# Attention biases moved into the weights' last row and to POOL, and unread full-array products in the rounds

### What does this kernel compute?

```python
def _L0_attn_ref(x, W_attn, b_attn, W_proj, b_proj):      # 16 heads of 8
    qkv = x @ W_attn + b_attn
    q, k, v = ...                                          # split by head
    att = einsum('bhtd,bhsd->bhts', q, k) / sqrt(D) + alibi_causal_mask
    y = einsum('bhts,bhsd->bhtd', softmax(att), v)
    return y @ W_proj + b_proj

def _L1_attn_ref(x, Wqkv, bqkv, Wout, bout):               # window of 64
    qkv = x @ Wqkv.T + bqkv
    scores = einsum('bhncd,bhnld->bhncl', qc, kb) / sqrt(d)
    attn = softmax(where(band, scores, -inf))
    o = einsum('bhncl,bhnld->bhncd', attn, vb)
    return o @ Wout.T + bout

x = x + 0.5 * ffn0(layernorm(x));  x = x + attn0(layernorm(x));  x = x + 0.5 * ffn0(layernorm(x))
x = x + 0.5 * ffn1(layernorm(x));  x = x + attn1(layernorm(x));  x = x + 0.5 * ffn1(layernorm(x))
```

### Which lines change?

The normalised rows have their last column set to 1, and the last contraction row of the query/key and value weights is replaced by the bias, after the old last row has been subtracted from the other rows (as the feed-forward of F1 did already). With this the bias products of queries, keys and values fall away; in A0 a product with `addw` is left, which adds the position terms. The projection bias is added to the residual by POOL. From the third round of a sequence on, TensorE also runs 2 (A0) or 3 (A1) products of 128 x 128 x 224 per round, into columns of PSUM that nobody reads.

```diff
+FILL = {"A0": 2, "A1": 3}
...
-        valid = sb("valid", [P, SEQ + 2 * PAD])
...
-        addf = [x.rearrange("p (s c) -> p s c", s=2) for x in (big[:, 2048:3072], stage[:, 0:1024])]
+        lastf = [x.rearrange("p (s c) -> p s c", s=2) for x in (big[:, 2048:3072], stage[:, 0:1024])]
+        addf = v2[:, 0:2].rearrange("p e q c -> p e (q c)")
...
+            def values_less_last():
+
+                pool.wait_ge(ld["a0"], 16 * len(LOADS["a0"]))
+                for a in range(2):
+                    pool.tensor_tensor(wv[a][:], wv[a][:], lv[a][:], ALU.subtract).then_inc(setup["wv"], 1)
...
                     def step(item):
-                        now, far = item(0), item(3)
+                        now, nxt, far = item(0), item(1), item(3)
+                        if nxt:
+
+                            i, _ = nxt
+                            pool.wait_ge(s["xn"], 2 * (i + 1))
+                            xs = X[:, bass.ds(i * 2, 2), :]
+                            pool.tensor_tensor(xs, xs, bp[a][:].unsqueeze(1).broadcast_to([P, 2, P]),
+                                               ALU.add).then_inc(s["xb"], 1)
...
+                dve.tensor_tensor(wqkf, wqkf, lastf[a], ALU.subtract).then_inc(setup["wsc"], 1)
+                dve.wait_ge(setup["wsc"], 2 * attn.index(n) + 1)
                 dve.tensor_scalar(wqkf[:, 0, :], wqkf[:, 0, :], HD ** -0.5, None, ALU.mult).then_inc(setup["wsc"], 1)
-                dve.tensor_scalar(addf[a][0:2, 0, :], addf[a][0:2, 0, :], HD ** -0.5, None, ALU.mult)\
-                   .then_inc(setup["asc"], 1)
...
-                dve.wait_ge(setup["ah"], attn.index(n) + 1)
-                dve.scalar_tensor_tensor(out=addw[:], in0=addw[:].bitcast(F32), scalar=cols[:, 3:4], in1=addf[a],
-                                         op0=ALU.mult, op1=ALU.add).then_inc(setup["al"], 1)
...
+                    dve.memset(xn[:, 0:4, P - 1:P], 1.0)
...
-                            dve.tensor_scalar(xn[:, 2 * par + t, 0:P], tile_of(X, i * 2 + t), mv[:, t, 0:1],
+                            dve.tensor_scalar(xn[:, 2 * par + t, 0:P - 1], X[:, bass.ds(i * 2 + t, 1), 0:P - 1]
+                                              .rearrange("p a c -> p (a c)"), mv[:, t, 0:1],
                                               rstd[:, t:t + 1], ALU.subtract, ALU.mult).then_inc(s["xn"], 1)
...
                                 dve.wait_ge(s["pj"], i + 1)
+                                dve.wait_ge(s["xb"], i + 1)
...
-                            mm3(o, wqkh[:, side, w], wqkl[:, side, w], xTh[:, 0:SEQ], xTl[:, 0:SEQ], stop=False)
-                            ins = pe.matmul(o, addw[:, side, w], addx[:], start=False, stop=True)
+                            ins = mm3(o, wqkh[:, side, w], wqkl[:, side, w], xTh[:, 0:SEQ], xTl[:, 0:SEQ],
+                                      stop=not causal)
+                            if causal:
+                                ins = pe.matmul(o, addw[:, side, w], addx[:], start=False, stop=True)
...
+                    def fill():
+
+                        for _ in range(FILL[kind]):
+                            pe.matmul(PS[:, 7, 2 * H * (HD + 1):], identb[:],
+                                      masksb[:].rearrange("p a c -> p (a c)")[:, 0:512 - 2 * H * (HD + 1)],
+                                      start=True, stop=True)
...
-                                pe.matmul(o, xTp[:, lo:lo + P], wv[a][:], start=True, stop=False)
-                                ins = pe.matmul(o, valid[:, lo:lo + P], bv[a][:], start=False, stop=True)
+                                ins = pe.matmul(o, xTp[:, lo:lo + P], wv[a][:], start=True, stop=True)
...
                         for r in range(NR):
+                            if now and r >= 2:
+                                fill()
                             if nxt:
                                 scores_open(*nxt, r)
...
-                                    pe.matmul(o, attT[:, t, :], wp[a][:], start=True, stop=False)
-                                    ins = pe.matmul(o, ones1[:], bp[a][:], start=False, stop=True)
+                                    ins = pe.matmul(o, attT[:, t, :], wp[a][:], start=True, stop=True)
```

More of the change, by code:

```diff
@@ L114, in macaron @@
         wv = [sb(f"wv{a}", [P, P]) for a in range(2)]
-        bv = [sb(f"bv{a}", [P, P]) for a in range(2)]
+        lv = [sb(f"lv{a}", [P, P]) for a in range(2)]
         wp = [sb(f"wp{a}", [P, P]) for a in range(2)]
@@ L234, in tile_of @@
             return x[:, bass.ds(i, 1), :].rearrange("p a c -> p (a c)")
-        ld = {n: sem("ld_" + n) for n in ("x0", "x", "begin", "const", "w1a", "w1b", "f0", "a0", "wqk", "addx", "addw", "f1", "stage0", "stage1", "last", "zero")}
+        ld = {n: sem("ld_" + n) for n in ("x0", "x", "begin", "const", "w1a", "w1b", "f0", "a0", "wqk", "lqk", "addx", "addw", "f1", "stage0", "stage1", "last", "zero")}
         LOADS = {
@@ L239, in macaron @@
             "const": [(masks, "c_masks"), (tri, "c_tri"), (k128, "c_k128"),
-                      (cols, "c_cols"), (ids, "c_ids"), (rest, "c_rest"), (valid, "c_valid"), (small, "c_small")],
+                      (cols, "c_cols"), (ids, "c_ids"), (rest, "c_rest"), (small, "c_small")],
             "f0": [(b1, "b1_0"), (w2, "w2_0"), (b2, "b2_0")],
-            "a0": [(wv[0], "wv_0"), (bv[0], "bv_0"), (wp[0], "wp_0"), (bp[0], "bp_0"),
-                   (wv[1], "wv_1"), (bv[1], "bv_1"), (wp[1], "wp_1"), (bp[1], "bp_1")],
+            "a0": [(wv[0], "wv_0"), (lv[0], "lv_0"), (wp[0], "wp_0"), (bp[0], "bp_0"),
+                   (wv[1], "wv_1"), (lv[1], "lv_1"), (wp[1], "wp_1"), (bp[1], "bp_1")],
             "f1": [(v2, "w2_1"), (b2_all, "b2_1"), (router_w, "router_w"), (router_last, "router_last")],
@@ L262, in macaron @@
             "F0": "ln dln rstd xn0 xn tr xt xh xl0 xl lgt dch dlg ex cwt cwts yb up sg h dn acc",
[2 rows of a table removed]
-            "F1": "ln dln rstd one xn tr xt lgt dch oh cnt ntT incl sl ohT eidp eid scat idld unused idf xld0 xld1 trx xh xl up sg h trh hT dn y idt put0 put1 back acc",
+            "S": "wsc wh wl ah pads wv",
+            "A": "ln dln rstd xn xb tr xt xh xl qk hi qk16 v vs s mt mx mn qm st pf pl vl pv at atT atS pj acc rec",
+            "F1": "ln dln rstd xn tr xt lgt dch oh cnt ntT incl sl ohT eidp eid scat idld unused idf xld0 xld1 trx xh xl up sg h trh hT dn y idt put0 put1 back acc",
         }
@@ L359, in _ @@
                 sp.dma_start(wqkf, d["wqk_0"]).then_inc(ld["wqk"], 16)
-                sp.dma_start(addf[0], d["add_0"]).then_inc(ld["addw"], 16)
-            load("a0", "f1")
+                sp.dma_start(lastf[0], d["lqk_0"]).then_inc(ld["lqk"], 16)
+                sp.dma_start(addf, d["add_0"]).then_inc(ld["addw"], 16)
+            load("a0")
             sp.wait_ge(s_w1h, 2)
@@ L390, in _ @@
                     load_second(n)
+                if n == 0:
+                    sp.wait_ge(setup["ah"], 1)
+                    for dst, src in LOADS["f1"]:
+                        sp.dma_start(dst[:], d[src]).then_inc(ld["f1"], 16)
                 if n in ready_in and phases[ready_in[n]] == "A1":
@@ L396, in _ @@
                     sp.dma_start(wqkf, d["wqk_1"]).then_inc(ld["wqk"], 16)
-                    sp.dma_start(addf[1], d["add_1"]).then_inc(ld["addw"], 16)
+                    sp.dma_start(lastf[1], d["lqk_1"]).then_inc(ld["lqk"], 16)
                 if kind == "F1":
@@ L418, in _ @@
                 sp.wait_ge(ld["wqk"], 16)
+                sp.wait_ge(ld["lqk"], 16)
                 sp.wait_ge(ld["addw"], 16)
@@ L490, in _ @@
                                 w.step(pool.tensor_scalar(kp, kp, m_one, None, ALU.add))
+                    if n == 0:
+                        values_less_last()
                 elif kind[0] == "A":
+                    a = int(kind[1])
                     NR = len(ROUNDS["causal" if kind == "A0" else "window"])
+                    pool.wait_ge(ld["a0"], 16 * len(LOADS["a0"]))
                     def step(item):
-                        now, far = item(0), item(3)
+                        now, nxt, far = item(0), item(1), item(3)
[5 more added lines that the diff above has]
+                                               ALU.add).then_inc(s["xb"], 1)
                         for r in range(NR):
@@ L517, in _ @@
                     pool.wait_ge(s["sl"], m + 1)
-                    pool.wait_ge(s["one"], m + 1)
                     pool.wait_ge(s["xn"], NT * (m + 1))
@@ L573, in attention_weights @@
             def attention_weights(n):
-                a = int(phases[n][1])
-                act.wait_ge(setup["wsc"], attn.index(n) + 1)
+                act.wait_ge(setup["wsc"], 2 * attn.index(n) + 2)
                 act.activation(wqkh[:], wqkf, ACT.Copy).then_inc(setup["wh"], 1)
-                act.wait_ge(setup["asc"], attn.index(n) + 1)
-                act.activation(addw[:], addf[a], ACT.Copy).then_inc(setup["ah"], 1)
+                if attn.index(n) == 0:
+                    act.wait_ge(ld["addw"], 16)
```

(36 more changed lines are left out.)

### Where does the old version spend its time?

How to read it: one execution, slowest core, us unless ns; L and a number is a source line. 1 busy time by engine, 2 the same in 40 slices (tenths; PEclk the granted TensorE clock), 3 DMA queues, 4 the chain that set the end, 5 groups by cost and what they waited for, 6 DMA issues and landing times.

```text
span 978.8 us, 22061 instructions
## 1 busy us (share of the span) xinstructions
PE 791.4 (81%) x7978; PEld 618.9 (63%) x7979; DVE 513.9 (53%) x1414; ACT 399.0 (41%) x740; POOL 385.1 (39%) x469
## 2 busy tenths in 40 slices
PE   5898979999999699994058874999999997428882
PEld 4777756667676587784037753677777765417772
DVE  4678856678674277776323324645534443303332
ACT  4444316677677254331123321545542543013330
POOL 2345205566567244204614440325423334333442
PEclk9999967899797599995579996869855865558997
DMA  9610000000000100002211101000000000011112
GB/s 338 217 44 23 1 1 2 2 2 0 1 1 2 66 22 1 1 1 86 75 34 38 38 27 44 1 2 3 1 0 1 2 2 2 16 38 32 36 34 99
DMA packets 24523, 32.69 MB, mean 33 GB/s; under 512 B 10009, under 2 KB 17954, under 8 KB 23938
## 3 DMA queue, kind: packets, MB, share of 16 engines
q1 hardware_dynamic: 15440, 24.75, 8.0%
q0 software_dynamic: 2496, 5.13, 1.6%
q10 hardware_dynamic: 6514, 1.81, 0.8%
HBM read 22.46 MB, written 9.21 MB: 32 GB/s over the span
## 4 chain that ended last, share of the span: by engine, by line
PE 52%; issue 13%; DVE 12%; POOL 11%; ACT 5%; DMA 4%; SPq 1%; DVEq 0%; POOLq 0%; ACTq 0%
PE PS L1333 6%; POOL big L504 5%; PE PS L1182 4%; PE PS L1250 4%; PE PS L1417 4%; PE PS L1560 4%; PE PS L1183 3%; PE PS L1184 3%; POOL xs_dram L523 3%; PE PS L1361 2%; PE PS L1562 2%; PE PS L1561 2%; ACT big L748 2%; PE PS L1390 2%; PE PS L1201 1%
## 5 line engine op out<-in xcount | busy, mean ns | idle before, releaser
L504 POOL TENSOR_TENSOR big<-stage,big 128x512 f16<-128x512 f32 x160 | 183.9, 1165 | 169.3 <-ACT stage L676 168.8
L1026 DVE TENSOR_REDUCE mpad<-PS 128x4 f16<-128x512 f32 x96 | 66.7, 697 | 95.0 <-PE PS L1361 80.8
L672 ACT ACTIVATE big<-PS 128x512 f16<-128x512 f32 x160 | 96.0, 600 | 49.3 <-PE PS L1390 35.3
L1333 PE MATMUL PS<-masksb,identb 128*128 128x512 bf16 x256 | 102.0, 444 | 3.9 <-DVE q L1033 1.2
L433 POOL TENSOR_TENSOR rstd<-ve,halfpow 128x4 f32<-128x4 f32 (+1 forms) x32 | 27.7, 866 | 182.4 <-DVE ve L997 70.9
L676 ACT ACTIVATE stage<-PS 128x512 f32<-128x512 f32 x160 | 96.4, 603 | 2.4 <-POOL big L504 2.1
L1250 PE MATMUL PS<-w,big 128*128 128x128 f32 x576 | 80.8, 284 | 11.6 <-DVE big L937 11.6
L658 ACT ACTIVATE stage<-PS 128x512 f16<-128x512 f32 x64 | 38.5, 602 | 121.1 <-PE PS L1328 119.8
L1250 PEld LDWEIGHTS PS<-w,big 128*128 128x128 f32 x576 | 72.9, 194 | 23.6 <-DVE big L937 20.3
L901 DVE SCALAR_TENSOR_TENSOR residual<-PS,cw,residual 128x128 f32<-128x128 f32 x288 | 80.5, 342 | 5.9 <-PE PS L1250 5.9
L937 DVE SCALAR_TENSOR_TENSOR big<-PS,b,big 128x512 f32<-128x512 f32 x72 | 53.9, 749 | 43.8 <-ACT big L622 43.3
(11 more groups left out here) (224 smaller groups left out, 1819.2 us busy)
## 6 DMA issues: line engine op xcount, KB each, us to landing
stage<-in_w SPq DMA_DIRECT2D x8, 512.0 KB, 4.5
last_row<-in_w_last SPq DMA_DIRECT2D x8, 512.0 KB, 3.6
q<-xs_dram SPq DMA_DIRECT2D x46, 64.0 KB, 1.9
xs_dram<-mpad SPq DMA_DIRECT2D x10, 256.0 KB, 7.7
v<-in_w SPq DMA_DIRECT2D x1, 2048.0 KB, 9.6
xn<-yt_dram SPq DMA_DIRECT2D x2, 1024.0 KB, 6.1
big<-in_wqk SPq DMA_DIRECT2D x2, 512.0 KB, 5.1
out_x<-residual SPq DMA_DIRECT2D x1, 1024.0 KB, 3.9
```

The costliest lines, as they stand in the source:

```text
L504: pool.tensor_tensor(prob16[1][:, at_r, :, :], prob[:, r % 2, :, :], prob16[0][:, at_r, :, :], ALU.subtract).then_inc(s["pl"], 1)
L672: act.activation(prob16[0][:, (NR * par + r) % 8, :, :], sc, ACT.Exp)
L1026: dve.tensor_reduce(dst, PS[:, r % 2, :].rearrange("p (g k) -> p g k", g=G), AX.X, ALU.max, negate=True).then_inc(s["mx"], 1)
L1333: pe.matmul(PS[:, bank, :].rearrange("p (g k) -> p g k", g=G), identb[:], masksb[:, which, :].unsqueeze(1).broadcast_to([P, G, P]), start= ...
```

### What were the times without the change?

| | before |
|---|---|
| median of 3 runs | 982.79 us (979.79 to 982.84) |
| the profiled execution's own time | 980.61 us |
| its span | 978.8 us |
| mean granted TensorE clock | 0.826 |
| busy: TensorE matmul, weight load | 791.4 us (81%), 618.9 us (63%) |
| busy: VectorE, ScalarE, GpSimd (POOL) | 513.9 us, 399.0 us, 385.1 us |

### What happened to the run time?

The kernel now needs 2.9% less time.

| | before | after |
|---|---|---|
| median (range) of 4 runs each | 982.82 us (979.79 to 985.43) | 955.17 us (948.64 to 958.62) |
| ratio after / before | | 0.9712, 95% interval 0.9649 to 0.9775 |
| profiled execution, its span | 980.61 us, 978.8 us | 952.98 us, 951.2 us |
| mean granted TensorE clock | 0.826 | 0.874 |
| POOL busy | 385.1 us | 397.9 us |

The account below looks back on a forecast made before the run. TensorE's stream and its varying granted clock were taken to set the pace of both attention stages. Work of -3 and +8 us and clock gains of 22 and 12 us sum to -29 us: 954 us, between 930 and 988.

Parts of the forecast that it names:

- a gain of 3 us from work: Windowed attention: 20 removed bias passes against 18 unread products, net -0.4 us a sequence, -3 us for eight.
- 22 us from the clock: Windowed attention: unread full-array products hold TensorE's clock part of the time, 22 us back; at 361 matmuls per 20 us, 179 instead of 222.
- The premise: Both attentions: away from dense query/key products TensorE runs narrow work, 32 contraction rows or 64 columns; being busy does not hold the clock.
- the prediction's 2.1 and 1.7: Windowed attention, upper clock level, per sequence: 20 removed passes save 2.1 us, 18 unread products of 224 columns cost 1.7 us.
- 8 us of work added: Causal attention: loses 8 passes (0.85 us) and gains 20 products (1.9 us), +1.0 us a sequence, +8 us in all.
- 12 us of clock gained: Causal attention: unread full-array products hold the clock for part of the stage, 12 us back; at most 165 instead of 210 us.
- the prediction's other way: Both attentions: removed bias products also held the clock; windowed gains nothing, causal pays its filler; about 1000 us; slower had chance 0.20.
- beside the path: POOL's extra addition and the rearranged weight setup lie beside TensorE's path in the attention stages; no time was counted for them.

### Why the prediction had the right time and one wrong step

The prediction was 954 us, and 955.17 us were measured. Its way to that number gave the windowed stage a gain of 3 us from work (20 removed bias passes against 18 unread products, the filler, per sequence) and 22 us from the clock that the filler would hold. That so close a number came out is in part luck: the 22 us were half of what the upper level could give, 43 us, with no row for the half, and 25 us in windowed and 4 us in causal attention were forecast where the profiled executions show 28.3 and 1.2.

**The main cause is the removed bias passes in windowed attention.** Without any filler there the stage is about as fast as with it: 205.8 and 199.2 us, against 200.8 and 201.1 us, after 229.1 us before. The profiled executions, each stage from its first statistics to its last addition, with its mean granted clock:

| | windowed attention | causal attention |
|---|---|---|
| before | 229.1 us, 0.75 | 206.9 us, 0.84 and 213.0 us, 0.81 |
| bias passes removed, no unread products | 205.8 us, 0.76 and 199.2 us, 0.79 | 214.7 us, 0.76 and 232.0 us, 0.69 |
| unread products alone | 212.2 us, 0.94 and 212.1 us, 0.94 | 210.8 us, 0.92 |
| both | 200.8 us, 0.91 and 201.1 us, 0.90 | 205.7 us, 0.90 and 205.7 us, 0.90 |

(The stage that a kernel leaves unfilled counts as without; two numbers are two kernels.) With the passes gone and no filler, the windowed stage takes 23 to 30 us less at nearly the clock of before. Some 14 us of this are plain work at the upper level (1.8 us a sequence, below); the rest rests on the one profiled execution of that stage before. Filler alone takes the stage no lower than 212 us. The kernel with the biases moved and filler only in causal attention takes 953.66 us, 0.9804 of before (0.9699 to 0.9909), the same as the change within its spread. Both attentions without filler give 970.59 us, as causal attention then loses clock (below), and filler in both with the bias passes kept gives 967.44 us. The prediction's own rows had the size: 20 passes at 0.21 us for the lower level and half that for the upper are 2.1 to 4.2 us a sequence, 17 to 34 us for eight. It netted this against the filler, and so did not see that the passes alone could carry the stage.

**The step that failed: crediting the windowed stage's gain to the clock that the filler holds.** As a sum the split holds: the period at the upper level (granted clock 1.00, from one sequence's addition to the residual to the next) is 22.0 us before and 21.9 us after, so against the kernel before the gain shows as a higher clock. But the filler is not needed for it. It was forecast to give 22 us there; once the passes are gone, adding it changes the stage by 5 us less to 2 us more. The premise was too strong as well: that away from the query and key products TensorE runs only narrow products, 32 contraction rows or 64 columns. The rounds before already held 16 full-array products of 512 columns per sequence, those of the mask, here as a group of the windowed stage before (600 to 822 us; busy, mean ns, idle before):

```profile
L1333 PE MATMUL PS<-masksb,identb 128*128 128x512 bf16 x128 | 53.5, 467 | 0.9 <-DVE q L1033 0.7
```

That full-array products raise the clock is right: the stage's clock went from 0.75 to 0.94 without any other change, and from 0.91 to 0.67 when the change's filler was cut to 32 contraction rows (the kernel then takes 1058.05 us). But a higher clock has to pay for the filler. The upper-level period of windowed attention is 22.0 us before, 20.2 with the passes removed, 23.7 with filler alone and 21.9 with both: the passes are worth 1.8 us and the filler costs 1.7 us a sequence, close to the prediction's 2.1 and 1.7. Eight sequences of filler make 14 us, and a pause of TensorE of 4.3 to 4.7 us comes with it in all five kernels that have filler in this stage and in none of the three others. In the change the clock is at 0.50 from the pause's end at 689 us to 697 us, and this one period takes 29.5 us in place of 21.9. So the filler costs some 21 us, for a clock that gives back about as much once the passes are gone. With the passes still there the stage had more to win, 229 to 212 us. So the two parts do not add: 23 to 30 us and 17 us alone, 28 us together in the profiled executions.

The Trainium skill ("TensorE: Matmul & The Clock Gate", in "Part 1: The HAM clock gate") tells of two levels, 1.2 and 2.4 GHz; the trace agrees, with stretches at 0.50 and 1.00. It also says that the gate goes by how busy TensorE has recently been. Here busy time in the records did not decide: 20.00 of 20 us at 0.50 before, and 20.00 of 20 at 1.00 after.

**Causal attention.** Forecast: 8 us of work added, 12 us of clock gained, 4 in all; measured 1.2 us gained (7.3 us against the other profiled execution of the same causal program). The upper-level period rose by 0.7 us a sequence (forecast 1.0), and the clock from 0.84 to 0.90. Here the prediction's other way had a true core: that the removed products were full-array work too, so that the clock falls without them. Without them and without filler the stage had a lower clock, 0.76 and 0.69 after 0.84 and 0.81, and took 215 and 232 us; in windowed attention the clock did not fall, 0.76 and 0.79 after 0.75. So the filler earns 9 to 26 us here, but mostly by giving back what the moved biases took. Kernels that differ in this filler alone: 970.59 us without and 953.66 us with it when windowed attention has none, 982.68 and 955.17 us when it has.

**What was beside the path stayed there.** POOL adds the projection bias in 0.73 us a sequence, and VectorE's waits after name no such addition. The stretch between the two attentions takes 267.4 to 267.5 us in the four other kernels with moved biases, 267.1 before, and 270.4 in the profiled execution of the change, which no run explains.

**What stays open.** The same causal program without filler had 0.76 in one kernel and 0.69 in another that differs only later on; no run tells why. The windowed stage of the kernel before was profiled once, and that kernel's times spread from 954.08 to 986.67 us with its clock from 0.854 to 0.818, so a difference of under 10 us between two of these kernels settles nothing. Against the medians of its 14 later executions, 974.35 and 977.04 us, the change's 955.17 us are a gain of 19 and 22 us rather than 27.7.

### What carries over to other kernels?

A change with a cost and its remedy in one should be priced one by one before they are netted: here each alone shows what the sum hides, and in one stage the remedy was not needed, as the removed work carried the gain. Here products that nobody reads raised TensorE's clock where they used the full array (0.75 to 0.94 in windowed attention), but they must give back more than they take; try them stage by stage, and again after each removal of real work. Where the clock moves between executions, compare periods at one level, and stages, before kernels.

### What did the runs show of the hardware?

Products of 32 contraction rows, as many and as wide as the full-array ones, did not hold the clock: 0.67 against 0.91 in windowed attention, 257.2 against 200.8 us. Nor did busy time hold it: TensorE was busy for 244.1 of those 257.2 us.

The pause: as the second pass through the loop starts, windowed attention with filler leaves TensorE 4.3 to 4.7 us without an instruction, and the profile shows nothing that it waits for. In the change it lies at 684.3 to 689.0 us. From 684 to 692 us the queue that loads instructions moves three packets:

```profile
q8 instruction: 3, 0.05, 3.6%
```

Over the windowed stage that queue moves 28 or 29 packets with filler there, 20 before and 18 with the passes removed and no filler there. Three packets alone make no pause: the kernel before moves as many from 675 to 690 us without one. A longer loop on TensorE being loaded again fits this; no run tried a shorter one, so it is argued, not shown.
